# Attention scores in two parts of a rounded four-byte format, split over two banks, with the routing steps of the last tiles moved

**Profiler page.** How to read it: one execution, slowest core, us unless ns; L and a number is a source line. 1 busy time by engine, 2 the same in 40 slices (tenths; PEclk the granted TensorE clock), 3 DMA queues, 4 the chain that set the end, 5 groups by cost and what they waited for, 6 DMA issues and landing times.

```text
span 495.4 us, 10543 instructions
## 1 busy us (share of the span) xinstructions
PE 460.7 (93%) x4249; PEld 230.4 (47%) x4249; DVE 200.6 (40%) x758; ACT 315.8 (64%) x413; POOL 155.1 (31%) x182
## 2 busy tenths in 40 slices
PE   6989999999999999999899895789999999999983
PEld 4423333343433434334343333357777777776631
DVE  5730310017362164624735746603343433433346
ACT  3639999989899898998759881413323323232314
POOL 4000000000105701047100764530656656566500
PEclk8989999999999999999969998799999999999997
DMA  4377889900001100001000108024655656510182
GB/s 111 82 157 175 172 191 376 353 18 2 1 3 34 56 2 3 1 28 53 7 1 3 33 27 260 9 62 114 195 144 147 174 178 191 169 46 20 40 314 85
DMA packets 51403, 50.01 MB, mean 101 GB/s; under 512 B 7415, under 2 KB 43519, under 8 KB 51354
## 3 DMA queue, kind: packets, MB, share of 16 engines
q1 hardware_dynamic: 46746, 43.22, 30.3%
q0 software_dynamic: 4608, 6.11, 3.9%
HBM read 29.64 MB, written 22.82 MB: 106 GB/s over the span
## 4 chain that ended last, share of the span: by engine, by line
PE 83%; DVE 8%; ACT 3%; issue 3%; DMA 2%; POOL 1%; SPq 0%; ACTq 0%; POOLq 0%; DVEq 0%
PE banks L740 23%; PE banks L750 22%; PE banks L928 15%; PE banks L947 8%; PE banks L689 2%; PE banks L763 2%; PE banks L915 2%; PE banks L881 1%; ACT probs L580 1%; PE banks L807 1%; POOL slots_dram L484 1%; PE banks L786 1%; PE banks L976 1%; PE banks L798 1%; DVE stats L1409 1%
## 5 line engine op out<-in xcount | busy, mean ns | idle before, releaser
L580 ACT ACTIVATE probs<-banks 128x1024 f32<-128x1024 f32 x256 | 238.8, 1084 | 28.5 <-PE banks L740 28.1
L740 PE MATMUL banks<-region,kst 75*32 75x512 bf16 x2048 | 138.9, 383 | 0.6 <-ACT probs L580 0.6
L750 PE MATMUL banks<-probs,vals 128*32 128x512 f32 x1024 | 134.7, 601 | 0.7 <-ACT probs L580 0.6
L493 POOL DMA_INDIRECT routed_dram<-region x80 | 78.2, 977 | 61.0 <-DVE region L1387 41.2
L740 PEld LDWEIGHTS banks<-region,kst 75*32 75x32 bf16 x2048 | 49.2, 96 | 102.3 <-issue 52.8
L484 POOL DMA_INDIRECT slots_dram<-rows,slot_u x64 | 62.7, 980 | 103.1 <-DVE slot_u L1281 85.1
L629 ACT ACTIVATE xnT<-banks 128x320 f32<-128x320 f32 x64 | 28.0, 437 | 81.1 <-PE banks L928 81.1
L928 PE MATMUL banks<-region 128*128 128x320 f32 x256 | 75.4, 437 | 1.8 <-ACT region L621 0.9
L928 PEld LDWEIGHTS banks<-region 128*128 128x128 f32 x256 | 45.8, 190 | 24.7 <-issue 9.2
L1376 DVE TENSOR_TENSOR region<-xnT,banks 128x320 f32<-128x320 f32 x64 | 31.2, 488 | 53.2 <-ACT xnT L629 53.2
L476 POOL COPY rows<-xf 128x512 f32<-128x512 f32 x14 | 8.0, 614 | 140.4 <-DVE xf L1199 137.6
(11 more groups left out here) (186 smaller groups left out, 366.0 us busy)
## 6 DMA issues: line engine op xcount, KB each, us to landing
slots_dram<-blank SPq DMA_DIRECT2D x16, 325.0 KB, 9.1
region<-slots_dram SPq DMA_DIRECT2D x32, 130.0 KB, 2.4
routed_dram<-zeros SPq DMA_DIRECT2D x16, 256.0 KB, 7.7
region<-L_ffn_wg_dram SPq DMA_DIRECT2D x16, 256.0 KB, 3.3
region<-L_ffn_wu_dram SPq DMA_DIRECT2D x16, 256.0 KB, 3.5
region<-L_ffn_wd_dram SPq DMA_DIRECT2D x16, 256.0 KB, 2.8
region<-qsplit SPq DMA_DIRECT2D x9, 384.0 KB
probs<-routed_dram SPq DMA_DIRECT2D x2, 1024.0 KB, 9.2
```

The source lines that it names most:

```text
L493: gp.indirect_dma_start(out=routed_dram[:, :], out_offset=bass.IndirectOffsetOnAxis(ap=yrow[:, k % XR, c:c + 1].bitcast(U32), axis=0), in_ ...
L580: sc.activation(probs[:, p % PBUFS, :], banks[:, s:s + 2, :].rearrange("p a n -> p (a n)"), ACT.Exp, scale=SCALE).then_inc(exp_done, 1)
L740: last = te.matmul(banks[cg * VW:(cg + 1) * VW, 2 * (p % SBUFS) + j, :].rearrange("p (h n) -> p h n", h=REP), kst[:, keys + cg * VW:keys + ...
L750: mm = te.matmul(banks[32 * g:32 * g + VW, PV_BANK, :], vals[:, g, (t // KT) * KT + kt, :], probs[:, (p - 1 + g // 2) % PBUFS, g % 2 * CH: ...
```

**Starting point.**

| what | value |
|---|---|
| median of 3 runs | 491.37 us (491.12 to 498.25) |
| the profiled execution | 497.12 us, its span 495.4 us |
| busy in the span: PE, ACT, DVE, POOL | 460.7, 315.8, 200.6, 155.1 us |
| first exponential starts | 35.98 us |
| ScalarE loads the next table after the last exponential | 296.24 us |
| chain that ended last, PE's share | 83% |
| granted clock, 240 to 270 us | 0.83 (1.00 in the windows from 60 to 240 us) |

**Reference program.**

```python
def _L0_attn_ref(x, Wq, Wk, Wv, Wo):
    q = (x @ Wq).reshape(B, T, 16, 8)
    k = (x @ Wk).reshape(B, T, 4, 8)
    v = (x @ Wv).reshape(B, T, 4, 8)
    k = jnp.repeat(k, 4, axis=2); v = jnp.repeat(v, 4, axis=2)
    weights = softmax(einsum('bqhd,bkhd->bhqk', q, k) * 8 ** -0.5, axis=-1)
    return einsum('bhqk,bkhd->bqhd', weights, v).reshape(B, T, 128) @ Wo
...
x = x + _layernorm(_L0_attn_ref(_layernorm(x), Wq, Wk, Wv, Wo))
x = x + _layernorm(_L0_ffn_ref(_layernorm(x), centroids, bias, wg, wu, wd, sg, su, sd))
```

**Patch.** The scores are now made from two parts of a rounded four-byte format (`float32r`) instead of three of bfloat16: 4 products of parts stacked as 32 rows, and 2 rows for the shift. Heads 0 to 7 lie on partitions 0 to 33 and heads 8 to 15 on partitions 64 to 97. A pair's scores are two products, each 34 rows by 128 columns by 512, one from each set of partitions and each into a bank of its own. The landed keys and queries have to be rounded by a copy ahead of the products: four copies for the keys (`round_k`, one of them on ScalarE) and one for each tile of queries on VectorE (`round_q`), into a buffer of two tiles. GpSimd clears the rows of the shift (`blank_q`). The bfloat16 middle parts of q and k fall away. The sums of tiles 11 to 15 are copied out of their bank by ScalarE between exponentials (`copy_sums`), no longer by VectorE (`take`). In tiles 12 to 15 the routing steps stand at other pairs, VectorE's work is in another order, and for the fourth part the choice's places are worked out before the last tile is divided. Before the first pair TensorE makes 5 idle products instead of 4.

```diff
--- before.py
+++ after.py
+COPIED_FROM = 11
-NPART = 3
+NPART = 2
 PROD = NPART * HD
 SHIFT0 = NPART * PROD
 STACK = SHIFT0 + NPART
+SIDE = 64
+ROWS = SIDE + STACK
+HALF = GROUPS // 2
+AHEAD = 2
 LIMIT = 50.0
-ONES = 0x3F803F80
...
-        kst = sb("kst", [STACK, CHUNKS * GROUPS * CH], BF16)
+        kst = sb("kst", [ROWS, CHUNKS * HALF * CH], F32R)
+        qst = sb("qst", [ROWS, AHEAD, HEADS // 2, P], F32R)
-        qst = region[0:STACK, :].bitcast(BF16)
+        qlanded = region[0:ROWS, :]
+        klanded = rows[0:ROWS].rearrange("p t j w -> p (t j w)")[:, 0:2 * HALF * CH]
...
             def read_q(c, tokens, landed):
                 sp.wait_ge(q_stored[c], 16)
-                for a in range(NPART):
-                    sp.dma_start(qst[a * PROD:(a + 1) * PROD, :].rearrange("p (h n) -> p h n", h=HEADS)[:, :, tokens],
-                                 qsplit.rearrange("(h d) c n -> (d c) h n", d=HD)[:, :, tokens]).then_inc(landed, 16)
+                for side in range(2):
+                    for a in range(NPART):
+                        at = side * SIDE + a * PROD
+                        sp.dma_start(qlanded[at:at + PROD, :].rearrange("p (h n) -> p h n", n=TOK)[:, :, tokens],
+                                     qsplit[side * SIDE:(side + 1) * SIDE].rearrange("(h d) c n -> (d c) h n", d=HD)[:, :, tokens]).then_inc(landed, 16)
...
+            def blank_q(t):
+
+                for side in range(2):
+                    at = side * SIDE + SHIFT0
+                    gp.memset(region[at:at + SHIFT0, :].rearrange("r (h n) -> r h n", n=TOK)[:, :, t * P:(t + 1) * P], 0.0).then_inc(q_blank, 1)
+                    pool.wait_ge(q_blank, 2 * t + side + 1)
...
             def hi_q(c):
 
                 act.wait_ge(q_psum, c + 1)
+                if c == CHUNKS - 1:
+                    act.wait_ge(maxima, CHUNKS + 1)
                 if c >= QBUFS:
                     act.wait_ge(q_stored[c - QBUFS], 16)
-                sc.copy(qparts[:, c % QBUFS, 0, :], banks[:, 2 + c, :]).then_inc(q_hi, 1)
-
-            def mid_q(c):
-
-                act.wait_ge(q_rest, c + 1)
-                sc.copy(qparts[:, c % QBUFS, 1, :], qrest[:, c % 2, :]).then_inc(q_mid, 1)
+                sc.copy(qparts[:, c % QBUFS, 0, :].bitcast(F32R), banks[:, 2 + c, :]).then_inc(q_hi, 1)
 
             def hi_k(b):
 
                 act.wait_ge(qkv_psum, 2 * b + 2)
-                sc.copy(kparts[64 * b:64 * b + 64, 0, :], banks[64 * b:64 * b + 64, K_BANK, :]).then_inc(k_hi, 1)
-
-            def mid_k(b):
-
-                act.wait_ge(k_rest, b + 1)
-                sc.copy(kparts[64 * b:64 * b + 64, 1, :], krest[64 * b:64 * b + 64, :]).then_inc(k_mid, 1)
+                if b:
+                    act.wait_ge(maxima, CHUNKS + BATCH)
+                sc.copy(kparts[64 * b:64 * b + 64, 0, :].bitcast(F32R), banks[64 * b:64 * b + 64, K_BANK, :]).then_inc(k_hi, 1)
...
+            act.wait_ge(k_blank, 2)
+            act.wait_ge(k_stacked[0], K_STACK)
+            sc.copy(kst[:, 0:HALF * CH], klanded[:, 0:HALF * CH]).then_inc(k_rounded[0], 1)
...
+            def copy_sums(t):
+
+                act.wait_ge(pv_ready, t + 1)
+                act.wait_ge(attT_psum, t + 1 - CT)
+                sc.copy(attT[:, t % CT, :], banks[:, PV_BANK, :]).then_inc(pv_copied, 1)
 
             gates_at = {7 * SEG + 2: 0, 11 * SEG + 2: 1, 14 * SEG + 1: 2, PAIRS - 1: 3}
             for p in range(PAIRS):
...
                 s = 2 * (p % SBUFS)
                 sc.activation(probs[:, p % PBUFS, :], banks[:, s:s + 2, :].rearrange("p a n -> p (a n)"),
                               ACT.Exp, scale=SCALE).then_inc(exp_done, 1)
+                if p % SEG == 1 and p // SEG > COPIED_FROM:
+                    copy_sums(p // SEG - 1)
                 if p in gates_at:
                     gate(gates_at[p])
+            copy_sums(TILES - 1)
...
             def score_pair(p):
 
                 t, kt = p // SEG, p % SEG // 2
-                for j in range(2):
-                    g = 2 * (p % 2) + j
-                    keys = (t // KT) * (2 * GROUPS * CH) + (kt // CT * GROUPS + g) * CH + kt % CT * P
-                    asked = qst.rearrange("r (h n) -> r h n", n=TOK)[:, g * REP:(g + 1) * REP, t * P:(t + 1) * P]
-                    for cg in range(P // VW):
-                        last = te.matmul(banks[cg * VW:(cg + 1) * VW, 2 * (p % SBUFS) + j, :].rearrange("p (h n) -> p h n", h=REP),
-                                         kst[:, keys + cg * VW:keys + (cg + 1) * VW], asked, start=True, stop=True)
+                g = p % 2
+                if p % SEG == 0:
+                    pe.wait_ge(q_rounded, t + 1)
+                    if t % KT == 0:
+                        pe.wait_ge(k_rounded[t // KT * 2], 1)
+                if p % (KT * SEG) == SEG // 2:
+                    pe.wait_ge(k_rounded[t // KT * 2 + 1], 1)
+                keys = ((t // KT * 2 + kt // CT) * HALF + g) * CH + kt % CT * P
+                for side in range(2):
+                    rows_of = slice(side * SIDE, side * SIDE + STACK)
+                    last = te.matmul(banks[:, 2 * (p % SBUFS) + side, :].rearrange("p (h n) -> p h n", h=REP),
+                                     kst[rows_of, keys:keys + P], qst[rows_of, t % AHEAD, g * REP:(g + 1) * REP, :], start=True, stop=True)
                 last.then_inc(scores_ready, 1)
+
+            def sums_out(t):
+
+                return (pv_taken, t + 1) if t < COPIED_FROM else (pv_copied, t - COPIED_FROM + 1)
 
             def weigh(p):
 
                 t, kt = p // SEG, p % SEG // 2
                 if kt == 0 and t:
-                    pe.wait_ge(pv_taken, t)
+                    pe.wait_ge(*sums_out(t - 1))
                 for g in range(GROUPS):
                     mm = te.matmul(banks[32 * g:32 * g + VW, PV_BANK, :], vals[:, g, (t // KT) * KT + kt, :],
-                                   probs[:, (p - 1 + g // 2) % PBUFS, g % 2 * CH:(g % 2 + 1) * CH],
+                                   probs[:, (p - 1 + g % HALF) % PBUFS, g // HALF * CH:(g // HALF + 1) * CH],
                                    start=(kt == 0), stop=(kt == KT - 1))
                 if kt == KT - 1:
                     mm.then_inc(pv_ready, 1)
...
-            idle_products(4, xnT[:, 1, :], CH)
+            idle_products(5, xnT[:, 1, :], CH)
             pe.wait_ge(values_ready, 1)
-            pe.wait_ge(rows_set, 32)
-            pe.wait_ge(k_stacked[0], N_STACK)
...
             steps = {
-                (0, 12): rest_of_first,
                 (1, 6): centroids, (1, 11): turn(0, (centT_ready, 1)),
                 (2, 3): turn(1, (att_ready, 1)),
                 (3, 3): turn(2, (att_ready, 2)), (3, 12): ready_to_go_on,
-                (4, 3): turn(3, (att_ready, 3)), (4, 6): turn_back(0), (4, 9): project(0),
+                (4, 3): turn(3, (att_ready, 3)), (4, 6): turn_back(0), (4, 9): project(0, range(0, 2)), (4, 12): project(0, range(2, 4)),
                 (5, 10): turn(4, (proj_taken, 1)),
-                (6, 1): turn_normed(0, (att_ready, 5)), (6, 3): score(0), (6, 7): turn(5, (scores_taken, 1)),
+                (6, 1): turn_normed(0, (att_ready, 5)), (6, 4): score(0), (6, 9): turn(5, (scores_taken, 1)),
                 (7, 3): positions(0, (att_ready, 6)), (7, 7): turn(6, (pos_taken, 1)),
-                (8, 3): turn(7, (att_ready, 7)), (8, 6): turn_back(1), (8, 9): project(1),
+                (8, 3): turn(7, (att_ready, 7)), (8, 6): turn_back(1), (8, 9): project(1, range(0, 2)), (8, 12): project(1, range(2, 4)),
                 (9, 10): turn(8, (proj_taken, 2)),
-                (10, 1): turn_normed(1, (att_ready, 9)), (10, 3): score(1), (10, 7): turn(9, (scores_taken, 2)),
+                (10, 1): turn_normed(1, (att_ready, 9)), (10, 4): score(1), (10, 9): turn(9, (scores_taken, 2)),
                 (11, 3): positions(1, (att_ready, 10)), (11, 7): turn(10, (pos_taken, 2)),
-                (12, 2): turn(11, (att_ready, 11)), (12, 4): turn_back(2), (12, 6): project(2),
-                (13, 3): turn_normed(2, (proj_taken, 3)), (13, 5): score(2), (13, 7): turn(12, (scores_taken, 3)),
-                (14, 2): turn(13, (att_ready, 13)), (14, 4): turn_back(3), (14, 6): positions(2, (attnT_ready, 4)), (14, 9): project_behind(3, (pos_taken, 3)),
-                (15, 2): turn_normed(3, (proj_taken, 4)), (15, 4): score(3), (15, 7): turn(14, (scores_taken, 4)),
+                (12, 3): turn(11, (att_ready, 11)), (12, 5): turn_back(2), (12, 7): project(2, range(0, 2)), (12, 9): project(2, range(2, 4)),
+                (13, 3): turn(12, (proj_taken, 3)), (13, 6): turn_normed(2, (att_ready, 13)), (13, 9): score(2),
+                (14, 1): positions(2, None), (14, 4): turn(13, (pos_taken, 3)), (14, 7): turn_back(3), (14, 10): project(3),
+                (15, 3): turn(14, (proj_taken, 4)), (15, 6): turn_normed(3, (att_ready, 15)), (15, 9): score(3),
             }
...
+            positions(3, None)()
             turn(15, None, TAIL_BANK)()
```

(133 more changed lines are left out.)

98 lines of the change are left out of this document (28 added, 70 removed).

**Effect.** The changed kernel took 515.5 us (median of 4 runs, 512.7 to 521.2) against 494.8 us before (4 runs): 1.04 times as long, 95% interval 1.025 to 1.055. Ratios and intervals leave out executions in a slower state, here the one of 521.2 us. The profiled execution took 513.1 us and its span is 511.3 us, 15.9 us more than the 495.4 us before.

A forecast was written before the change was run, and what follows sets the result against it. The prediction took ScalarE's exponentials to bound the attention stage: 244 us, 16 us less. With some 2 us saved behind the stage and the start unchanged, 491.4 - 18 gave about 474 us, range 467 to 487 us.

The forecast's parts named there:

- about 5 us of stalls: Attention stage: rounding copies of tiles 13 to 15 stand behind long normalisations on VectorE, so scores can start late; about 5 us.
- its adverse case of 520 us: Attention stage: products run in sequence in several passes, or TensorE gets its lower clock; about 520 us; slower by over 2%: 0.09.
- Unchanged within 1 us: Start of the kernel: middle parts fall away, rounding copies come in, so its length changes by no more than 1 us.
- its round as 1.83 us: Attention stage before the change: two pairs cost TensorE 0.97 us of scores and 0.86 us of weighing, before any routing step.
- a pair's two products run side by side: Attention stage, scores: the two products of a pair were expected to run at the same time on TensorE.
- To fall by a third to a half: Attention stage: the scores, 138.9 us in all on TensorE, were to fall by a third to a half.
- the slack that was to hide its routing steps: Attention stage: with cheaper scores TensorE has spare time for its routing steps and ScalarE sets the pace; no size given.
- ScalarE's pace of 0.916 us a pair: Attention stage: ScalarE's own exponential pace, 0.916 us a pair, or 234.5 us for 256 pairs.
- my sum for the stage: Attention stage: 234.5 us of exponentials plus gates, copies of sums and stalls; 244 us with the stalls, 16 us less.
- the copies of sums and the gates, put at 4.5 us: Attention stage, ScalarE: about 1 us for the gates and about 3.5 us for the five copies of sums taken over.
- the 7.3 us of idle time ahead of the first pair: Attention stage before the change: part of ScalarE's 28.1 us idle behind the scores, counted as inside the stage.
- The 2 us from an earlier placing of the fourth part: Path behind the attention stage: working out the fourth part's places earlier takes some 2 us from it.

**Why the prediction was wrong.**

The prediction was 474 us, 18 us less than before, with 77% for faster. The kernel became 4% slower, and its span grew by 15.9 us, so 34 us separate the forecast change from the measured one.

**The main cause: three stalls that were seen and priced far too low.** This is the step that failed first and most. The prediction said that the rounding copies of query tiles 13 to 15 stand behind long normalisations on VectorE, and gave "about 5 us of stalls" (tile 14's copy in fact stood behind a choice of experts). They cost 25.6 us. With nothing but these three copies put one place earlier the last 48 exponentials took 48.6 us instead of 74.2, and the kernel ran in 489.2 us instead of 515.5 (495.7 before, in the same session). Two things were left out of the 5 us. First, each wait is long: the output projection of tiles 8 to 11 ends at 235.96 us, VectorE works on their normalisation until 241.8, and then comes the copy; TensorE has no more scores to make from 238, and ScalarE none to take from 239.3. In sum TensorE waited 13.6 us for the copies. Second, each wait lowers the clock: behind it two pairs take 1.86 + 1.15 = 3.01 us instead of 1.83, which loses 1.18 us each time. The 12 us that remain of the 25.6 are about what ten such double pairs lose (an estimate, 10 times 1.18; the trace has eight whole ones and two that are partly at full clock). The prediction had the lower clock only as a state of the whole stage, in its adverse case of 520 us; that number came near, but for another reason: the granted clock was 1.00 from 60 to 210 us with the new products.

The Trainium skill, "TensorE: Matmul & The Clock Gate", in its Part 1 on the clock gate, says that the low clock is the default state and that activity releases it. Around the gaps the trace agrees: the granted clock was 0.50 from 240 to 250 us, at the end of the first gap and behind it, and 1.00 there in the kernel whose copies were moved. One run shows that busy time in the trace is not enough for the upper level: with both score products of a pair on the same partitions TensorE was busy from 60 to 90 us without a break, at a granted clock of 0.50.

**The start.** "Unchanged within 1 us" missed by 4.8. I compared the work on q and k and did not look at TensorE's own program. The branch for large scores, skipped here, had grown from a loop over 32 products into 512 products written out. Behind it TensorE stood 4.51 us instead of 1.37; with the branch short it was 1.08 us. In the long gap, and not in the short one, the queue for instructions moved a packet of 16 KB. The fifth idle product and a longer stretch at the lower clock then made the idle products 6.96 us long instead of 5.40. The keys and queries of the first pair were ready at 32.8 us, the first exponential came at 40.75; in the five kernels with the branch written out it came at 40.8 to 42.1.

The Trainium skill, "Runtime: NRT & Kernel Launch", section "Instruction fetch mechanics", says that a taken branch to a target outside what is already fetched has to wait for a fetch. That agrees with both runs: 1.08 us with the short branch, and still 4.91 us with the keys and queries in two bytes, which halves the product instructions of the branch, going by how such products show where they run. A cost in proportion to the length would have fallen by half.

**The products.** The prediction read the scores of two pairs as 0.97 us of TensorE's time and its round as 1.83 us. That was a stretch at ScalarE's pace; where TensorE is behind, the kernel before needs 0.86 + 0.86 = 1.72 us. That a pair's two products run side by side was right: put on the same partitions, four of them take 1.12 us instead of 0.66. "To fall by a third to a half" was too much: two pairs' scores fell from 0.86 us (both kernels read where TensorE catches up) to 0.66, less than a quarter. And the weighing behind them, four products in eight instructions, unchanged in number and shape, went from 0.86 to 0.99 us. TensorE's least time for two pairs therefore fell only from 1.72 to 1.65 us, and the slack that was to hide its routing steps stayed small. That weighing step is as long with two-byte scores (1.00 us), so the format is not its cause. The cause stays open: the change of shape from the products next to it, and the new order in which the weighing reads the probability tiles, came together, and neither was tried alone. The Trainium skill, "TensorEngine Tiling (Array Packing)", under "When to Use Tiling", puts twofold row tiling beside a contract dimension (the rows of a product) of 64. Here, with 34 rows on each of two sets of partitions, the gain was 1.7.

**What was right.** ScalarE's pace of 0.916 us a pair, and that it would set the stage once TensorE was not held up. Without the stalls my sum for the stage was 239 us; with the copies moved it took 247.1. In that kernel 7.2 us of idle time of ScalarE are left (16.1 us less 8.9 ahead of the first pair): the slack that the products did not bring. Two other terms were too high: the copies of sums and the gates, put at 4.5 us, took 2.4 us of ScalarE's time in the stage. Most of the rest is 0.10 us for each break in the row of exponentials, as a single one takes 1.02 us and one in a row 0.916. The prediction also counted the 7.3 us of idle time ahead of the first pair into the stage; only 20.8 us of the 28.1 lie inside. Its sum does not use that number. The 2 us from an earlier placing of the fourth part came out as 1.4 us, but with the old order put back this stretch was as short (197.6 against 197.8 us), so the reordering is not shown to have brought it.

**The sum of the miss:** 20.6 us from the stalls beyond the 5 allowed, 8.1 us by which the rest of the stage was longer than its sum, missing slack above all, 4.8 us from the start, 0.6 us behind the stage: 34.1 us, against 33.9 from the rounded totals.

**What to carry to other kernels.**

When a producer is put into another engine's fixed order of work, write down for each instance when its result is due and what stands ahead of it. Then price a gap of TensorE as the wait plus the stretch at half clock behind it: here each of three gaps cost, on the average, 4.5 us of waiting and 4 us more. Shortening a product pays only as far as the whole round of TensorE gets shorter, so read the neighbours' rows too, in a stretch where TensorE is behind. And code that never runs is not free: look at the gap behind a branch whenever its body grows.

**What the runs showed of the hardware.**

- A skipped branch with all products written out held TensorE 4.5 to 4.9 us, and 1.1 us when its body was a short loop. Half as many product instructions in it did not shorten the wait (4.91 us). In each long gap one 16 KB packet of the instruction queue moved, in the short gaps none.
- Behind TensorE's gaps of 4.64, 5.38 and 3.62 us the granted clock was 0.50 for a while, and the same two pairs took 3.01 us instead of 1.65. In another run it was 0.50 from 60 to 90 us with TensorE busy throughout.
- Four products of 34 rows, 128 columns and 512 wide, in pairs on two sets of partitions: 0.66 us in the four-byte rounded format and 0.54 us in two bytes; all on one set, 1.12 us in four bytes.
- Four weighing products of 32 columns (eight instructions) took 0.86 us between 32-column score products and 0.99 to 1.00 us between 128-column ones, whatever the format of the scores. The order in which they read the probabilities changed too, so the shape is not shown to be the cause.
